# Splitting the channel mixing of two feed-forward parts: the branch product kept in DRAM between two passes

## The edit

y of every group is made in a pass of its own (`make_y`) and stored to a DRAM scratch; `mix` loads it again and does only row mixing and post. The y pass of the first half runs during the first balancing, that of the second half during the second balancing, interleaved with `mix` of the first half; `mix` of the second half follows. The pre-mixing coefficients are dealt out ahead of the balancing, the first half's rows are read twice, all stores are issued by the SyncE queue, the last 16 groups alternate between two sets of four PSUM banks and four output places, and the balancing absorbs five times (10, 10, 10, 10 and 9 iterations). ScalarE's row statistics of the second half are spread over the y pass, six per group. The first FFN prefetches four groups for the projection and leaves the statistics of the next four to it.

```diff
-SETS, PRE = 5, 4
+SETS = 4
-ITERS_PER_ABSORB = 7
-ABSORBS = 7
+ABSORBED = (10, 10, 10, 10, 9)
+PER_STEP = 6
+FIRST_PLACES = {1: 1, 6: 2, 10: 3, 14: 4}
+SECOND_PLACES = {1: 0, 8: 2, 11: 3, 14: 4}
+SECOND_INNER = {5: 1}
...
+        other_op = [xp, yp, turned, rp_bank]
+        def banks_of(n):
+            return op if n < GH or n % 2 == 0 else other_op
...
         @block.sync
...
+            for k in range(RING):
+                load_again(k)
+            for n in range(GH):
+                sp.wait_ge(s["xp_full"], TWO + n + 1)
+                load_again(n + RING)
+                store_y(n)
+            load_y(0)
+            load_y(1)
+            for n in range(GH):
+                if n:
+                    store_y(GH + n - 1)
+                if n + RING < GH:
+                    sp.wait_ge(s["rows_read"], n + 1)
+                    load_again(GH + n + RING)
+                if n + 2 < GH:
+                    load_y(n + 2)
+                store_rows(n)
+            store_y(2 * GH - 1)
+            for n in range(GH, GH + YSLOTS):
+                load_y(n)
+            for n in range(GH, 2 * GH):
+                if n + YSLOTS < 2 * GH:
+                    load_y(n + YSLOTS)
+                store_rows(n)
+                if following and n - GH < G // 2:
+                    load_first_group(sp, following[0], s, xh, dst, n - GH)
...
         @block.tensor
...
+            def make_y(half):
+                pre_mix(begin)
+                pre_mix(begin + 1)
                 turn(begin)
                 for n in range(begin, end):
                     if n + 2 < end:
                         pre_mix(n + 2)
-                    mix_rows(n)
-                    post(n)
-                    if n + 2 < end:
-                        turn(n + 2)
+                    if half == 1:
+                        mix(n - GH)
                     if n + 1 < end:
-                        branch(n + 1)
+                        turn(n + 1)
+                    branch(n)
...
-            pe.wait_ge(s["squares"], SUMMED)
+            make_y(0)
+            wait_for_banks(0)
             coefficients_to_rows(0)
             values_to_tokens(1)
-            mix(0)
+            pre_to_rows(1)
+            pe.wait_ge(s["squares"], SUMMED)
+            make_y(1)
+            wait_for_banks(1)
             coefficients_to_rows(1)
-            mix(1)
+            for n in range(GH, 2 * GH):
+                mix(n)
...
         @block.scalar
...
+            def make_y(half):
+                pre_mixed(begin)
+                pre_mixed(begin + 1)
+                for n in range(begin, end):
+                    pre_turned(n)
+                    if n > begin:
+                        branched(n - 1)
+                    if n + 2 < end:
+                        pre_mixed(n + 2)
+                    if half == 0:
+                        statistics(n * PER_STEP, (n + 1) * PER_STEP)
+                        if n in FIRST_PLACES:
+                            absorb_functions(0, FIRST_PLACES[n])
+                        continue
+                    if n - GH in SECOND_INNER:
+                        absorb_functions(1, SECOND_INNER[n - GH])
+                    mixed(n - GH)
+                    if n - GH in SECOND_PLACES:
+                        absorb_functions(1, SECOND_PLACES[n - GH])
+                branched(end - 1)
```

More of the change, by code:

```diff
@@ L40 @@
 RING = 4
+YSLOTS = 4
 S = 16
@@ L57, with absorb_steps @@
 TAU_INV = 10.0
-ITERS_PER_ABSORB = 7
-ABSORBS = 7
+ABSORBED = (10, 10, 10, 10, 9)
+ABSORBS = len(ABSORBED)
 ASKS = 6 + 2 * ABSORBS
-ABSORB_STEPS = 12 * ITERS_PER_ABSORB - 3
-STEPS = 30 + ABSORB_STEPS * ABSORBS
+def absorb_steps(iterations):
+    return 12 * iterations - 3
+STEPS = 30 + sum(absorb_steps(n) for n in ABSORBED)
 EARLY = 16
@@ L199, in normalise, with load_first_group @@
                                 bias=m.row[:, 2, bass.ds(r, 1)])
[L202 to L212, removed]
+def load_first_group(sp, s, mixing, rows, src, n):
+    h = n % 2
+    sp.wait_ge(mixing["rows_read"], GH + n + 1)
+    sp.wait_ge(mixing["stored"][h], (n // 2 + 1) * 16 * Q)
+    sp.wait_ge(s["loaded"][h], (n // 2 + 1) * 16)
+    sp.dma_start(rows[:, n * Q:(n + 1) * Q, :], rows_of(src, n)).then_inc(s["loaded"][h], 16)
 def load_other_groups(sp, s, rows, src):
@@ L220, in load @@
                      rows_of(src, n)).then_inc(s["loaded"][h], 16)
+    with sp.Fori(G // 4, G, 1) as i:
+        for h in range(2):
+            load(i * 2 + h, h)
     with sp.Fori(G, BLOCKS * G // 2, 1) as i:
@@ L245, in statistics_buffers, with first_statistics @@
     m.row = m.sb("row", [P, 3, BLOCKS * R])
-def first_block_statistics(nc, e, m, s, rows):
+def first_statistics(nc, e, m, s, rows):
     nc.vector.memset(m.bn[:, :, :], 0.0).then_inc(s["zeroed"], 1)
     e.wait_ge(s["zeroed"], 1)
-    for half in range(2):
-        row_statistics(nc, e, m, s, rows, 0, half)
+    row_statistics(nc, e, m, s, rows, 0, 0)
 def pool_roots(nc, e, m, s, call, minus_half):
@@ L377, in ffn_program @@
         lg = m.sb("lg", [P, HALVES * GH, NL])
-        lw = m.sb("lw", [P, GH, NL])
-        z, pr, tmp = (m.sb(n, [P, GH, 16]) for n in ("z", "pr", "tmp"))
+        z_pr = m.sb("z_pr", [P, 2, GH, 16])
+        z, pr = (z_pr[:, k, :, :] for k in range(2))
+        lw = z_pr[:, :, :, :].rearrange("p k g e -> p (k g e)")[:, 0:GH * NL].rearrange("p (g l) -> p g l", l=NL)
+        tmp = m.sb("tmp", [P, GH, 16])
         uv, luv = (m.sb(n, [P, 2, GH, 4]) for n in ("uv", "luv"))
@@ L406, in ffn_program, with evicted_until, y_slot, out_slot @@
         tp = [op[2], op[3], xp, yp]
+        other_op = [xp, yp, turned, rp_bank]
         part_ps, lp = op[0][:, 0:2 * GT], op[1][:, 0:2 * NL]
         w_sum_ps = turned[:, 0:NLP]
-        off_ps = turned[:, 0:Q * GH * 4]
+        pre_ps = turned[:, 0:Q * GH * 4]
+        off_ps = turned[:, Q * GH * 4:2 * Q * GH * 4]
         tokens_ps = rp_bank[:, GH * SETS * 4:GH * SETS * 4 + 4 * GH]
         shift_ps = rp_bank[:, GH * SETS * 4 + 4 * GH:GH * SETS * 4 + 5 * GH]
-        junk = [op[2], op[3], xp, yp]
+        junk = op
+        stored = s["stored"] + s["y_stored"]
+        def banks_of(n):
+            return op if n < GH or n % 2 == 0 else other_op
+        def evicted_until(n):
+            return EIGHT + (n if n <= GH else n - 1) * Q
+        def y_slot(n):
+            return y_in[:, n % 2, :] if n < GH else y_slots[:, n % YSLOTS, :]
+        def out_slot(n):
+            return n % 2 if n < GH else n % 4
+        def out_rows(n):
+            slot = out_slot(n)
+            return (mixed_rows if slot < 2 else ring)[:, slot % 2 * Q:(slot % 2 + 1) * Q, :]
+        def stores_until(n):
+            other = 16 + GH * 16 if out_slot(n) >= 2 else 0
+            return other + sum(out_slot(k) == out_slot(n) for k in range(n)) * 16 * Q
+        def y_loads_until(n):
+            return (1 + GH + n // 2) * 16
+        def y_of(n):
+            return y_rows[n * P:(n + 1) * P, :]
         block = ctx.enter_context(nc.Block())
@@ L441, in _ @@
                     load(i * 2 + h, h)
[L442 to L447, removed]
-            sp.wait_ge(s["parts"], HALVES * GH // 2)
[L450 to L461, removed]
+            sp.dma_start(wb[:, :, :], w_branch).then_inc(s["weights"], 16)
+            def load_again(k):
+                h = k % 2
+                sp.wait_ge(s["again"][h], (k // 2 + 1) * 16)
+                sp.dma_start(ring[:, (k % RING) * Q:(k % RING + 1) * Q, :],
+                             rows_of(src, k % GH)).then_inc(s["again"][h], 16)
@@ new lines, in store_y, with load_y @@
+            def store_y(n):
+                sp.wait_ge(s["y_in"], ONE + n + 1)
+                sp.dma_start(y_of(n), y_slots[:, n % 2, :]).then_inc(s["y_stored"][n % 2], 16)
+            def load_y(n):
+                h = n % 2
+                if n < 2:
+                    sp.wait_ge(s["y_stored"][h], 16 + 16)
+                elif n < GH:
+                    sp.wait_ge(s["o_full"], EIGHT + (n - 1) * Q)
+                elif n < GH + YSLOTS:
+                    for k in range(2):
+                        sp.wait_ge(s["y_stored"][k], 16 + GH * 16)
+                else:
+                    sp.wait_ge(s["o_full"], EIGHT + (n - YSLOTS + 1) * Q)
+                sp.wait_ge(s["loaded"][h], y_loads_until(n))
+                sp.dma_start(y_slot(n), y_of(n)).then_inc(s["loaded"][h], 16)
@@ new lines, in store_rows @@
+            def store_rows(n):
+                sp.wait_ge(s["o_out"], EIGHT + (n + 1) * Q)
+                out = dst[n * Q * P:(n + 1) * Q * P, :].rearrange("(q r p) c -> q p r c", q=Q, r=Q)
+                for q in range(Q):
+                    sp.dma_start(out[q], out_rows(n)[q * TPR:(q + 1) * TPR, :, :]).then_inc(stored[out_slot(n)], 16)
+            for h in range(2):
+                if following:
+                    sp.sem_inc(following[0]["loaded"][h], 16)
+            sp.wait_ge(s["parts"], HALVES * GH // 2)
@@ new lines, in _ @@
```

(236 more changed lines are left out.)

26 lines of the change are left out of this document (13 added, 13 removed).

## The program it belongs to

```python
def ffn(x):
    x_norm = x * rsqrt(mean(x * x) + RMS_EPS)
    H_res = sinkhorn_log(x_norm @ W_res.T + H_res_base)      # 4x4 per token, 50 iterations, tau 0.1
    H_pre = softmax(x_norm @ W_pre.T + H_pre_base)
    H_post = softmax(x_norm @ W_post.T + H_post_base)        # softmax over 4
    H_res = (1 - g) * I + g * H_res
    y = einsum('btnc,btn->btc', x_streams, H_pre) @ W_branch # 512x512
    return einsum('btij,btjc->btic', H_res, x_streams) + einsum('btc,btn->btnc', y, H_post)

x = x + 0.5 * ffn(layernorm(x))
x = x + scan(layernorm(x))          # projection, then a selective scan over 2048 steps, 16 states
x = x + 0.5 * ffn(layernorm(x))
```

## Where the time went without the edit

| | |
|---|---|
| median of 3 runs | 3980.28 us (3978.29 to 3993.36) |
| the profiled execution, its own time | 3992.22 us |
| its span in the profile | 3990.4 us |
| TensorE busy | 3514.1 us (88%) |
| VectorE busy | 3359.2 us (84%) |
| ScalarE busy | 2686.1 us (67%) |
| GpSimd busy | 2668.7 us (67%) |
| mean granted TensorE clock | 0.939 |
| DMA | 382.93 MB, 96 GB/s over the span |

### Profiler output for the unedited kernel

How to read it: one execution, slowest core, us unless ns; L and a number is a source line. 1 busy time by engine, 2 the same in 40 slices (tenths; PEclk the granted TensorE clock), 3 DMA queues, 4 the chain that set the end, 5 groups by cost and what they waited for, 6 DMA issues and landing times. The chain is left out here.

```text
span 3990.4 us, 101678 instructions
## 1 busy us (share of the span) xinstructions
PE 3514.1 (88%) x33256; PEld 2547.1 (64%) x33256; DVE 3359.2 (84%) x5317; ACT 2686.1 (67%) x5414; POOL 2668.7 (67%) x2449
## 2 busy tenths in 40 slices
PE   7358778889999999999999999999999999852768
PEld 6212235477777877877787777878777777640223
DVE  7969334089999999999999999999999999787850
ACT  5644368667777767777776777777777777555434
POOL 0011110089999999999998999999999999301111
PEclk9669789999999999999999999999999999885979
DMA  8226588642123112213212312211321111550735
GB/s 301 95 84 191 163 252 305 203 84 62 41 53 73 41 39 72 51 40 65 62 42 49 73 41 51 62 52 35 78 54 41 41 39 35 202 199 24 210 92 140
DMA packets 362412, 382.93 MB, mean 96 GB/s; under 512 B 80781, under 2 KB 212493, under 8 KB 361613
## 3 DMA queue, kind: packets, MB, share of 16 engines
q1 hardware_dynamic: 238494, 237.80, 21.0%
q10 hardware_dynamic: 123440, 138.96, 12.2%
HBM read 240.91 MB, written 135.79 MB: 94 GB/s over the span
## 5 line engine op out<-in xcount | busy, mean ns | idle before, releaser
L1557 POOL TENSOR_TENSOR scan_ch<-scan_hs,scan_c_bc 128x512 f32<-128x512 f32 x2048 | 2530.1, 1280 | 214.1 <-DMA scan_c_bc<-projected 127.2
L1518 DVE TENSOR_TENSOR_SCAN scan_hs<-scan_decay,scan_h_last,scan_bx 128x512 f32<-128x512 f32 x2048 | 2439.7, 1258 | 37.4 <-PE scan_bx L1600 34.5
L1381 ACT ACTIVATE scan_decay<-scan_neg_dt,scan_a_pos 128x512 f32<-128x512 f32 x2048 | 1405.6, 711 | 0.2 <-DVE scan_hs L1518 0.2
L1600 PE MATMUL scan_bx<-scan_b_diag,scan_u_time 64*128 64x128 f32 x16384 | 1200.0, 286 | 24.2 <-DVE scan_hs L1518 18.0
L1626 PE MATMUL scan_acc<-spare_spare,scan_ch 128*128 128x128 f32 x8192 | 1194.2, 283 | 19.2 <-POOL scan_ch L1557 9.5
L1600 PEld LDWEIGHTS scan_bx<-scan_b_diag,scan_u_time 64*128 64x128 f32 x16384 | 1004.3, 189 | 290.0 <-DVE scan_hs L1518 157.2
L1626 PEld LDWEIGHTS scan_acc<-spare_spare,scan_ch 128*128 128x128 f32 x8192 | 886.6, 141 | 261.9 <-POOL scan_ch L1557 87.5
L469 POOL TENSOR_TENSOR spare_spare<-spare_spare,ffn_const 128x16 f32<-128x16 f32 x4 | 11.6, 2895 | 454.3 <-DVE spare_spare L317 454.3
L1351 ACT ACTIVATE scan_ln1p<-scan_work 128x512 f32<-128x512 f32 x128 | 76.7, 599 | 313.4 <-PE scan_work L1577 313.4
L479 POOL TENSOR_TENSOR ffn_pre_blk<-ffn_const,ffn_ms 128x128 f32<-128x128 f32 x64 | 26.7, 420 | 345.3 <-PE ffn_xp L594 260.6
L610 PE MATMUL ffn_yp<-ffn_wb,ffn_xpT 128*128 128x512 f32 x512 | 246.4, 627 | 0.0
(11 more groups left out here) (212 smaller groups left out, 3581.4 us busy)
## 6 DMA issues: line engine op xcount, KB each, us to landing
carried_rows<-x_dram SPq DMA_DIRECT2D x32, 1024.0 KB, 6.7
x<-spare_spare ACTq DMA_DIRECT2D x128, 256.0 KB, 3.9
carried_rows<-x SPq DMA_DIRECT2D x32, 1024.0 KB, 7.2
normed<-project_xT ACTq DMA_DIRECT2D x8, 4096.0 KB, 19.1
spare_spare<-normed SPq DMA_DIRECT2D x128, 256.0 KB, 2.8
scan_x_blk<-x SPq DMA_DIRECT2D x128, 256.0 KB, 2.7
x<-scan_o_sb ACTq DMA_DIRECT2D x128, 256.0 KB, 2.2
ffn_rows<-x SPq DMA_DIRECT2D x32, 1024.0 KB, 6.4
```

Of the source, the lines that this page charges most:

```text
L1381: A.activation(decay[:, n % RSLOTS, :], neg_dt[:, j % 2, :], ACT.Exp, scale=a_pos[:, j % DT, n:n + 1]).then_inc(s["decay"], 1)
L1518: V.tensor_tensor_scan(hs[:, n % HSLOTS, :], decay[:, n % RSLOTS, :], bx[n // 2 % 2][:, n % 2::2], h_last[:, j % DT, n:n + 1], ALU.mult, A ...
L1557: POOL.tensor_tensor(ch[:, n % GSLOTS, :], hs[:, n % HSLOTS, :], c_bc[:, par, n, :], ALU.mult).then_inc(s["scaled"], 1)
L1600: mm = PE.matmul(bx[p % 2][:, first:first + P], u_time[rows, j % 2, a, :], b_diag[rows, par, p, a, :, :].rearrange("p t e -> p (t e)"), st ...
```

## Timing with the edit

Run time went down by 2.7%.

The kernel took 3877.1 us (median of 4 runs, 3866.35 to 3880.77) against 3979.28 us for the kernel before in the same runs: ratio 0.9733, 95% interval 0.9717 to 0.9749. The profiled execution after took 3873.82 us; the one before (3992.22 us) lay 13 us above its own median, so the two traces differ by 118 us where the medians differ by 102.

A forecast was written before the change was run, and what follows sets the result against it. The prediction took TensorE to bound each FFN's last mixing before the change and transfers after it. Terms of -65, -28 and about -5 us summed to -98, so 3882 us, range 3830 to 3940.

The forecast's parts named there:

- bound by TensorE before: Second half's mixing in each FFN, run alone: TensorE sets its pace, busy 76 of the second FFN's final 90 us.
- 16 groups at 4.2 us plus a ramp of 5 us, 72 us: End of the second FFN: stores of 1 MB and y loads of 0.25 MB per group replace 138 us, 65 us less.
- TensorE's branch work is gone, so transfers are the limit: Last mixing: branch matmuls, 246 us in the whole kernel, leave; 2.75 us of ScalarE evictions stand against 4.2 us of transfers.
- The first y pass just fits beside the first balancing at 5.5 us of ScalarE per group, and both balancings stay within 10 us of before: First y pass moves 24 MB in 80 us; the middle stage moves 36 MB in 120 us, about the balancing's length.
- about 5 us for both FFNs: Balancings: two absorptions less each save some 5 us, 20 us in all, of which only 5 are counted.
- 12 MB of prefetch given up cost the projection 25 to 30 us: First FFN's end prefetches 4 MB, not 16; its stage shrinks about 55 us, the projection loses 25 to 30 us.
- Slower if the 64 MB more were not hidden: Added row reads and y traffic on the stores' queue: 213 us against 120 saved, near 4075 us; slower had chance 0.05.
- -65 - 28 - 5: Savings in us: second FFN's last mixing, first FFN's last mixing less the projection's loss, and shorter balancings; sum -98.

## Review

### Why the prediction was right

The prediction was 3882 us in a range of 3830 to 3940; 3877.1 us was measured.

The main cause is the last mixing of each FFN, as forecast: 138.8 to 84.5 us in the second FFN and 145.2 to 93.8 us in the first, 106 us together. The prediction called it bound by TensorE before, and that was right only by a little: two loops of almost the same length ran there. ScalarE's loop of evictions and store issues set the pace, 7.4 to 8.2 us per group, with the issues 46% of the chain of waits from 3895 to 3912 us. With the store issues moved to SyncE in the kernel before, TensorE was the whole chain at 7.19 us per group, the stage took 131.1 us and the kernel 3962.22 us, ratio 0.9954. So the gain hung on taking the branch product, 3.44 of these 7.19 us, off TensorE: with y of the second half put back into its own mixing, and nothing else but the second set of PSUM banks given up, the kernel took 3954.27 us, the stage 130.9 us, and TensorE was busy 30 of 30 us. Whether moving y would have done with the stores left on ScalarE was not tried.

The steps one by one:

- *16 groups at 4.2 us plus a ramp of 5 us, 72 us.* The mechanism held and the size was low: 84.5 us. The rate is 265 to 274 GB/s in the steady part, not the 300 taken from a stretch of loads, and the transfers were at 78 GB/s in the first 10 us because the first groups must be mixed and evicted first. Leaving out 12 y loads of each FFN, 3 MB, shortened the stage to 77.2 us in the second FFN and from 93.8 to 82.0 us in the first, so transfers are the limit.
- *TensorE's branch work is gone, so transfers are the limit.* This left out a step. Without the branch product, and with one set of PSUM banks, the stage takes 112.0 us: mixing (2.02), post (2.10) and evictions (2.43 us) run in a row, and TensorE, idle in between, is granted 0.50 of its clock; at the full clock the first two took 1.09 and 1.07 us, so most of the loss is the clock's. Of the 54 us in the second FFN, the moved stores give about 8 (138.8 to 131.1), moving y another 19 (to 112.0), and the second set of banks 27 (to 84.5); in the first FFN it is 8, 21 and 23. The order in which one counts matters, for the second set are the banks that y's chain used: they are free only because y is made elsewhere. The Trainium skill, "TensorE: Matmul & The Clock Gate", section "What's actually happening", says that the default state is throttled and that activity releases it; the traces agree (clock 0.50 with one set of banks, TensorE busy 16.8 of 30 us, and 1.00 with y put back, busy 30 of 30).
- *The first y pass just fits beside the first balancing at 5.5 us of ScalarE per group, and both balancings stay within 10 us of before.* This term was mis-sized. Six statistics and three evictions were counted at 0.6 us each; a statistic is 0.58 or 0.68 us and a read of its accumulator 0.19 us more, and the pass took 107 us in the second FFN, 6.7 us per group. On ScalarE the logarithms of the balancing stand between these, so VectorE waited 21.6 us for them in the first balancing in place of 5.7, and the first half's coefficients reached the rows 16 us later, counted from the first transposition (3655.9 against 3440.3 us before, 3616.3 against 3384.4 after). But before, the second half's softmax had waited behind two groups of mixing on ScalarE; now its last subtraction starts 254.6 us after the first transposition in place of 262.7. The delay was paid back, and the second half's coefficients stood 8 us earlier. So neither stretch stayed within 10 us: up to the first half's coefficients it took 15 us more in the second FFN and 18 in the first, and from there to the second half's 23 and 27 us less. From that subtraction to these coefficients it took 148.6 us before and 148.5 after, but 143.4 with y of the second half put back: what the fewer absorptions may save there, the y pass beside them takes back. What the absorptions do alone was not tried. I had counted about 5 us for both FFNs; the stretches ahead of the last mixing got 9.4 and 8.6 us shorter.
- *12 MB of prefetch given up cost the projection 25 to 30 us.* It cost 17 (221.4 to 238.3 us); the three variants of the changed kernel, all with the short prefetch, show 236 to 240, and the kernel before with its stores moved, which has the long one, 218.5. Why it is less than forecast was not tried.
- *Slower if the 64 MB more were not hidden.* They were hidden (67 MB in the trace's units): 450 MB against 383 in a shorter time, in stretches where the DMA engines had idled.

In sum -65 - 28 - 5 was forecast; the traces give -54.3 for the second FFN's last mixing, -51.4 + 16.9 = -34.5 for the first's with the projection, and -18 for what stands ahead of the two. The errors offset each other, so that the total came within 5 us is in part luck. The scan, which the change does not touch, is 11.6 us shorter in the one trace after; over the six traces it lies between 2607 and 2624 us. What moves it was not tried, and the traces differ by more than the medians do.

### To carry to other kernels

When an engine is the limit of a stage that waits for a long serial chain of another engine, move from it whatever does not need that chain's result, even at the price of a trip through DRAM, if the DMA engines idle there (0 GB/s beside the first balancing here). Then look at what the moved work leaves free: the PSUM banks were worth more (27 and 23 us) than the time that TensorE got back (19 and 21 us), since a single set lets mixing and eviction run only in turn, and TensorE, waiting, at half its clock. Price the stage that remains at the rate of its own traffic (270 GB/s with mostly stores), not at that of a stretch of loads (300 to 314). And time each engine's whole loop: here two of them, 7.4 and 7.2 us per group, stood so close that relieving ScalarE's alone gave 8 us of 54.

### What the hardware showed

With one set of banks the halved clock was not a start-up effect: TensorE worked 2.02 us on mixing and 2.10 on post, waited 2.6 us for evictions, and stayed at 0.50 (1.2 GHz) for 30 us on end (0.50 to 0.67 in the other windows of the stage). A second set brought the granted clock to between 0.50 and 1.00 in the windows of the stage, though the transfers made TensorE wait there too.

The first part of the projection reached a higher rate than the last mixing:

```profile
550.00:600.00 50.00, 44.54 (x194) 25.48 (x192) 31.18 (x72) 39.57 (x67) 1.64 (x1) 0.97 1.02 381
```

Loads from DRAM and large stores to it together moved 381 GB/s over 50 us, against about 270 in the last mixing of the second FFN at a DMA share of 0.9. The stores there are of 256 KB from 32 partitions each, those of the projection of 4 MB. That alone does not make the difference: in the last mixing of the first FFN, with the same stores, the changed kernel moved 403 GB/s from 440 to 460 us, while loads of 1 MB for the projection ran between them; it had moved 257 GB/s in the 10 us before, and 237 to 269 from 470 to 500 us. So about 270 GB/s is no ceiling for this queue's transfers together; what holds them there without such loads stays open. The Trainium skill, "DMA: Bandwidth & Descriptors", section "Where 436 GB/s comes from", lets the memory side bind at about 358 GB/s for transfers between DRAM and SBUF, half of what a memory stack gives to its two cores. This program runs on one core, the row above is higher, and the measurement decides.
